# Rounds of one block of 256 queries in a windowed-attention and FFN kernel on eight cores

**Profiler page.** The page is one execution under the profiler, slowest core; times in us unless marked ns, Lnnn a source line. Parts: engine busy times, 40 slices in busy tenths (PEclk is TensorE's granted clock), DMA queues, the critical chain, the costliest instruction groups (busy, mean ns, idle before and its releaser), DMA issues.

```text
span 1384.2 us, 29912 instructions; the slowest of 8 cores (1367.3 to 1384.2 us)
## 1 busy us (share of the span) xinstructions
PE 1273.0 (92%) x11612; PEld 800.3 (58%) x11648; DVE 839.7 (61%) x1282; ACT 705.9 (51%) x1062; POOL 0.2 (0%) x4
## 2 busy tenths in 40 slices
PE   4999899899989989998998999899577999999996
PEld 3566655586755567775556777566343444444442
DVE  3645555655565565556556555657366776767764
ACT  3445355555645565554556555468353444444454
POOL 0000000000000000000000000000000000000000
PEclk9999899999999999999999999899888999999999
DMA  8410101301110120011011001024612221221001
GB/s 255 124 59 28 39 13 36 77 11 27 40 39 17 37 80 14 20 40 42 14 45 52 17 17 25 19 73 150 202 41 84 77 76 49 89 77 46 16 31 46
DMA packets 69100, 77.67 MB, mean 56 GB/s; under 512 B 21600, under 2 KB 55648, under 8 KB 68704
## 3 DMA queue, kind: packets, MB, share of 16 engines
q1 hardware_dynamic: 68960, 75.75, 18.9%
HBM read 54.76 MB, written 20.97 MB: 55 GB/s over the span
## 4 chain that ended last, share of the span: by engine, by line
PE 65%; DVE 16%; ACT 8%; issue 7%; DMA 2%; DVEq 1%; SPq 0%; ACTq 0%
PE pv L548 12%; PE pj L475 9%; PE pj L476 9%; PE pj L477 9%; PE sps L521 6%; PE pj L490 4%; PE pj L492 4%; PE pj L491 4%; PE pff L620 1%; PE pff L621 1%; PE pff L619 1%; DMA xr<-xq 1%; PE po L571 1%; PE po L572 1%; DVE tq L936 1%
## 5 line engine op out<-in xcount | busy, mean ns | idle before, releaser
L821 DVE TENSOR_TENSOR pl<-pf,ph 128x1024 bf16<-128x1024 f32 x160 | 190.4, 1222 | 48.5 <-ACT ph L667 46.6
L667 ACT ACTIVATE ph<-pf 128x1024 bf16<-128x1024 f32 x160 | 163.5, 1053 | 83.9 <-DVE pf L893 83.0
L755 ACT ACTIVATE pf<-sps,killb 128x1024 f32<-128x1024 f32 (+2 forms) x232 | 179.8, 846 | 6.4 <-DMA killb<-killb_hbm 2.7
L490 PE MATMUL pj<-wv_hi,xs 128*128 128x256 bf16 x608 | 169.1, 278 | 14.3 <-DVE vb L821 8.4
L491 PE MATMUL pj<-wv_lo,xs 128*128 128x256 bf16 x608 | 168.8, 278 | 0.0
L492 PE MATMUL pj<-wv_hi,xs 128*128 128x256 bf16 x608 | 168.8, 278 | 0.0
L475 PE MATMUL pj<-xs,wk_hi 128*128 128x512 bf16 x312 | 122.3, 392 | 31.7 <-DVE xs L821 13.0
L521 PE MATMUL sps<-qt,kt 64*128 64x256 bf16 (+1 forms) x2304 | 119.7, 252 | 4.0 <-ACT pf L755 2.2
L476 PE MATMUL pj<-xs,wk_hi 128*128 128x512 bf16 x312 | 122.1, 391 | 0.0
L477 PE MATMUL pj<-xs,wk_lo 128*128 128x512 bf16 x312 | 121.5, 389 | 0.0
L893 DVE TENSOR_TENSOR pf<-pf,mask 128x256 f32<-128x256 f32 (+1 forms) x192 | 90.7, 509 | 39.3 <-ACT pf L755 38.3
(11 more groups left out here) (136 smaller groups left out, 2197.2 us busy)
## 6 DMA issues: line engine op xcount, KB each, us to landing
xst<-xt SPq DMA_DIRECT2D x20, 512.0 KB, 8.1
xr<-xq SPq DMA_DIRECT2D x16, 512.0 KB, 3.9
out<-ot SPq DMA_DIRECT2D x16, 512.0 KB, 2.6
raw<-wk SPq DMA_DIRECT2D x8, 512.0 KB, 4.1
raw<-wvt SPq DMA_DIRECT2D x8, 512.0 KB, 5.1
raw<-wq SPq DMA_DIRECT2D x8, 512.0 KB, 5.3
wfr<-wf SPq DMA_DIRECT2D x16, 256.0 KB, 4.3
ctx_scr_hi<-cst_hi SPq DMA_DIRECT2D x64, 64.0 KB, 1.7
```

Source lines behind the costliest of these rows:

```text
L490: e.matmul(bank[:, 0:256], x_hi, w_hi[:, w], start=(kc == 0), stop=False)
L667: return e.activation(dst, src, AF.Identity, bias=bias, scale=1.0)
L755: ins = e.activation(dst[:, :, p0:p0 + n], src[:, :, p0:p0 + n], AF.Exp, bias=killb[:, key:key + 1], scale=1.0)
L821: sub = lambda o, a, b: e.tensor_tensor(o, a, b, op=ALU.subtract)
```

**Timings so far.**

| what | value |
|---|---|
| time, median of 3 runs | 1385.89 us (1384.08 to 1387.14) |
| span of the profiled execution | 1384.2 us (cores 1367.3 to 1384.2) |
| its mean granted clock | 0.966 (cores 0.966 to 0.972) |
| PE busy | 1273.0 us, 92% |
| PEld busy | 800.3 us, 58% |
| DVE busy | 839.7 us, 61% |
| ACT busy | 705.9 us, 51% |
| DMA | 77.67 MB, mean 56 GB/s |

**Computes.**

```python
# layer: x (2, 8192, 1024), 16 heads of 64, window 256
q = rope(x @ Wq.T + bq) / 8;  k = rope(x @ Wk.T + bk);  v = x @ Wv.T + bv
# queries in blocks of 256; block c sees the 768 keys from 256 before it to 256 behind it
valid = (y >= xq) & (y <= xq + 512) & (kpos >= 0) & (kpos < s)
probs = softmax(where(valid, q k^T, -inf));  ctx = probs v
x = layernorm(x + ctx @ Wo.T + bo)
# FFN: x and the weight quantised per 32 values to fp6 e2m3 with a scale, and scaled back
x = layernorm(x + xd @ wd.T + bias)
```

**Patch.** The rounds are now one block of 256 queries each: 64 rounds and one to drain. A round has three groups of 512, 512 and 256 columns for each head. All masked 128-column tiles of the block stand in group 0, so there is one multiplication by a mask of 512 columns per head in a round (three of 256, 128 and 128 columns before). The scores of a block are now six pieces of 128 queries and two of 256, where they were two of 128 and four of 256. Each piece has 3 score matmuls and 5 value matmuls per head.

Each engine has its own written sequence for a round in place of one shared list. PE runs groups 0 and 1, one chunk, group 2, then the values of the round before, then the remaining chunks. The three parts of the rotation of Wq on DVE (`turn`) stand in three successive rounds. Wo is split from round 5 on, one eighth every six rounds, spilled to DRAM and loaded back in round 54. Five output projections (3 before), three first layer norms (2) and two quantisations (1) stand in the last rounds, and the tail runs correspondingly further ahead. The tiles in SBUF get fixed addresses.

```diff
+GROUPS = (
+    ((0, 0, 128, 0), (1, 128, 128, 128), (4, 0, 128, 256), (5, 128, 128, 384)),
+    ((1, 0, 128, 0), (4, 128, 128, 128), (2, 0, 256, 256)),
+    ((3, 0, 256, 0),),
+)
+WIDE = (512, 512, 256)
-NEARLY_O = 3
+NEARLY_O, NEARLY_N, NEARLY_X = 5, 3, 2
...
     for c in range(1, NC):
-        extra[made["K", c, 0] - 3].append(("wk", c, 0))
-        extra[made["Q", c, 0] - 2].append(("wq", c, 0))
+        weights[made["K", c, 0] - 2].append(("wk", c, 0))
+        for i in range(3):
+            weights[made["Q", c, 0] - 5 + i].append(("turn", c, i))
+        weights[made["Q", c, 0] - 2].append(("wq", c, 0))
...
-    for k in range(8):
-        extra[last + k // 2].append(("wo", k))
+        weights[6 * k + 5].append(("wos", k))
...
+        # tensor engine
+        for n in range(NB + 1):
+            if n < NB:
+                scores(n, 0)
+                scores(n, 1)
+            for ev in CHUNKS[n][:1]:
+                project(ev)
+            if n in O_AT:
+                oproj(O_AT[n], 0)
+            if n < NB:
+                scores(n, 2)
+            if n >= 1:
+                weigh(n - 1)
+            for ev in CHUNKS[n][1:]:
+                project(ev)
+            if n in O_AT:
+                oproj(O_AT[n], 1)
...
+        # scalar engine
+        for n in range(NB + 1):
+            for ev in CHUNKS[n - 1][-1:] if n >= 1 else []:
+                split_chunk(ev)
+            if n < NB:
+                exponential(n, 0)
+                exponential(n, 1)
+                probs_hi(n, 0)
+                probs_hi(n, 1)
+            for ev in X_AT[n]:
+                split_x(ev)
+            if len(CHUNKS[n]) >= 2:
+                split_chunk(CHUNKS[n][0])
+            if n < NB:
+                exponential(n, 2)
+                probs_hi(n, 2)
+            if n >= 1:
+                inverse_sums(n - 1)
+            for ev in CHUNKS[n][1:-1]:
+                split_chunk(ev)
+            if n >= 1:
+                ctx_hi(n - 1)
...
+        # vector engine
+        def mask_probs(n):
+            g = 3 * n
+            e.wait_ge(s_exp, g + 1)
+            p = pf[g % 2][:].rearrange("p (h q) -> p h q", h=2)
+            e.tensor_tensor(p, p, mask[:].unsqueeze(1).broadcast_to([128, 2, 512]),
+                            op=ALU.mult).then_inc(s_mask, 1)
```

More of the change, by code:

```diff
@@ L48, in rope_tables, with bias_runs @@
     return np.stack([own, other]) * 0.125
[L51 to L70, removed]
+def bias_runs(b, j):
+    runs = []
+    for key, _, n, col in GROUPS[j]:
+        k = 2 * b + key
+        k = k if k in PADS else 5
+        if runs and runs[-1][2] == k:
+            runs[-1] = (runs[-1][0], runs[-1][1] + n, k)
+        else:
+            runs.append((col, n, k))
+    return runs
 def first_use(ev):
     kind, c, i = ev
+    last = NB - 10 + i + LEAD if c == NC - 1 else NB
     if kind == "K":
-        return 10 * c + max(0, 5 * (2 * i - 2)) // 4
+        return min(last, 8 * c + max(0, 2 * i - 2))
     if kind == "Q":
-        return 10 * c + 5 * 2 * i // 4
-    return 20 * c + 5 * max(0, (i - 4) // 2) // 4 + 1
+        return min(last, 8 * c + 2 * i)
+    return 16 * c + max(0, (i - 4) // 2) + 1
 def last_use(ev):
@@ L115, in spread @@
     rounds, done, line = [], 0.0, 0.0
-    for k in range(ROUNDS):
+    for k in range(NB):
         line += max([0.0] + [(d - line) / max(1, at - k + 1) for at, d in due])
@@ L121, in spread @@
             old = previous(ev)
-            if old is not None and last_use(old) > k:
+            if old is not None and last_use(old) >= k:
                 break
@@ L139, in program_order @@
     for c in range(1, NC // 2):
         for h in range(2):
-            extra[made["V", c, 0] - 3 + h].append(("wv", c, h))
+            weights[made["V", c, 0] - 2 + h].append(("wv", c, h))
     for k in range(16):
[L143 to L147, removed]
-    for k in range(8):
-        extra[last + k // 2].append(("wo", k))
-    for i in range(3):
-        extra[last + 2 + i].append(("ctx", i))
@@ L152, in program_order @@
[L152 to L185, removed]
+        weights[3 * k + 3].append(("wfa", k))
+        weights[3 * k + 4].append(("wfc", k))
+        chunks[3 * k + 5].append(("wt", k))
+    for k in range(8):
+        weights[6 * k + 5].append(("wos", k))
+    return chunks, weights
+CHUNKS, WEIGHTS = plan()
+PJ = {ev: n for n, ev in enumerate(FIRST + [ev for r in CHUNKS for ev in r])}
 NPJ = len(PJ)
-NEARLY = len([ev for ev in ORDER[:ORDER.index(("S", 0))] if ev[0] in CHUNKS])
@@ new lines @@
+X_ORDER = [("x", u, h) for u in range(2) for h in range(2)]
+X_ORDER = [("x", 0, 0), ("x", 1, 0), ("x", 0, 1), ("x", 1, 1)] + [
+    ("x", u, h) for u in range(2, NU) for h in range(2)]
+XE = {ev: n for n, ev in enumerate(X_ORDER)}
+XSLOT = [0, 1, 2, 0, 1, 2, 0, 1, 0, 1]
+OPENING = [("wk", 0, 0)] + X_ORDER[:4] + [FIRST[0], ("wv", 0, 0), ("wv", 0, 1)]
+for _i, _ev in enumerate(FIRST[1:]):
+    OPENING += [X_ORDER[4 + _i], _ev]
+    if _i == 2:
+        OPENING.append(("wq", 0, 0))
+X_LATE = X_ORDER[4 + len(FIRST) - 1:]
@@ L202, in last_of @@
+X_AT = [X_LATE[3 * n:3 * n + 3] for n in range(NB + 1)]
+O_AT = {NB - NEARLY_O + t: t for t in range(NEARLY_O)}
+Q_AT = {NB - 3: 0, NB - 1: 1}
+N_AT = {NB - NEARLY_O + t + 1: t for t in range(NEARLY_N)}
 def last_of(*kinds):
@@ L283, in build_nc @@
[L283 to L310, removed]
+    cn = enter(guards, "cn", [128, 256])
+    cst = [[enter(guards, f"cst_{s}{i}", [128, 256], BF16) for s in ("hi", "lo")] for i in range(2)]
+    rope_sb = [enter(guards, f"rope{i}", [128, 256]) for i in range(2)]
+    mask = enter(guards, "mask", [128, 512])
+    ones = enter(guards, "ones", [128, 64], BF16)
@@ new lines, in build_nc, with at @@
+    cs = enter(guards, "cs", [128, 16])
+    bcol = enter(guards, "bcol", [128, 32])
+    brot = enter(guards, "brot", [128, 8])
+    btmp = enter(guards, "btmp", [128, 8])
+    warm = enter(guards, "warm", [128, 1])
+    wfs = enter(guards, "wfs", [128, 48])
+    XS = 0
+    W = XS + NU * 8192
+    KQ = W + 34816
+    PF = KQ + 2 * 8192
+    PP = PF + 2 * 4096
+    KT = PP + 2 * 10240
+    QT = KT + KR * 2048
+    VT = QT + QR * 2048
+    END = VT + VR * 1024
+    TOP = END + 6144
+    def at(place, name, shape, dt=F32):
+        scope = []
+        if place:
+            enter(scope, f"below_{name}", [128, place], mybir.dt.uint8)
+        t = enter(scope, name, shape, dt)
+        assert place + shape[1] * (4 if dt == F32 else 2) <= TOP
+        leave(scope)
+        return t
@@ new lines, in build_nc @@
+    z1 = [at(XS + 65536 + 4096 * i, f"z1_{i}", [128, D]) for i in range(4)]
+    bob = at(VT + 20480, "bob", [128, D])
+    bfb = at(VT + 24576, "bfb", [128, D])
+    junk = at(VT + 28672, "junk", [128, D], BF16)
+    xd = at(END, "xd", [128, D])
+    xdh, xdl = [[None, None], [None, None]]
+    xdh[0] = at(END + 4096, "xdh0", [128, D], BF16)
+    tq, eq = [[at(p + q, f"{n}{i}", [128, D]) for i, p in enumerate((KQ + 8192, PF))]
+              for n, q in (("tq", 0), ("eq", 4096))]
+    xdl[0] = at(W + 32768, "xdl0", [128, D], BF16)
@@ L314, in build_nc @@
     leave(A)
+    B = []
+    pt = [[enter(B, f"pt_{s}{i}", [128, D], BF16, True) for s in ("hi", "lo")] for i in range(2)]
+    pff = enter(B, "pff", [128, D], F32, True)
+    po = enter(B, "po", [128, D], F32, True)
+    leave(B)
     def bank_of(n):
@@ L381, in build_nc @@
     s_wfsp = sem("wf_spilled")
+    s_wosp = sem("wo_spilled")
     s_csp = [sem(f"ctx_spilled{i}") for i in range(2)]
-    s_wst = [sem(f"wo_in{i}") for i in range(4)]
+    s_woin = sem("wo_in")
     s_wfin = sem("wf_in")
@@ L503, in transpose_wf, with project, scores @@
             ins.then_inc(s_pj, 1)
-        def scores(g):
+        def project(ev):
+            {"K": project_kq, "Q": project_kq, "V": project_v, "wt": transpose_wf}[ev[0]](ev)
+        def scores(n, j):
+            g = 3 * n + j
+            c, b = divmod(n, 8)
             if g >= 2:
@@ L527, in scores @@
-            ins.then_inc(s_sc, 1)
-        def weigh(g):
-            e.wait_ge(s_p, g + 1)
-            for st in range(2):
-                s = 2 * g + st
-                c, b, r = step_of(s)
-                q = 8 * c + b
-                first = s % 5 == 0
-                if first and q >= 2:
-                    e.wait_ge(s_cfree, q - 1)
-                for p0, n, key in segments(b, r):
+            qo = qslot(c, b // 2)
+            for key, p0, m, col in GROUPS[j]:
+                key += 2 * b
+                chunks_ready(("Q", c, b // 2), ("K", c, key // 4))
+                q0 = qo + (b % 2) * 256 + p0
+                k0 = kslot(c, key // 4) + (key % 4) * 128
+                for kx, qx in ((0, 0), (0, 512), (512, 0)):
+                    for h in range(2):
+                        r0 = 64 * h
+                        ins = e.matmul(
+                            sps[g % 2][:, h * 512 + col:h * 512 + col + m],
+                            kt[r0:r0 + 64, k0 + kx:k0 + kx + 128],
```

(221 more changed lines are left out.)

578 lines of the change are left out of this document (187 added, 391 removed).

**Predicted.** The prediction took PE to bound the kernel, with its stops and slow clock as what the change can move. It summed 1386 - 35 - 35 + 18 = 1334 us, between 1298 and 1375 us.

**Effect.** Run time went down by 3.8%.

The kernel after takes 1333.21 us (median of 4 runs, 1332.82 to 1333.96) against 1386.04 us before: a ratio of 0.9623, 95% interval 0.9609 to 0.9637, which is 53 us less. The cores of the profiled execution span 1323.1 to 1332.4 us. In some executions of any kernel the cores of one die show a lower clock and take some per cent longer; they are left out of the times and ratios.

A forecast was written before the change was run, and what follows sets the result against it.

The forecast's parts named there:

- steady attention: From 200 to 950 us: spreading Wq's rotation over three rounds saves 35 us of 55 us of PE stops and slow clock.
- passage to the tail: From 950 to 1060 us: moving Wo's split out of the last rounds saves 35 us of 46 us.
- narrow score pieces: PE's score matmuls: a 128-column pair costs roughly 0.08 us instead of 0.055 us, adding 18 us in 64 blocks.
- The end: The drain behind the last tile: it was to stay as before, with no term in the sum.
- The way to a slower kernel: Score banks: PE waits 1 us each round for a bank or chunk's split, time near 1415 us; chance of slower 0.13.

**Why the prediction was right in its sum and wrong in most of its terms.**

The main cause of the 53 us is that the rotation of Wq on DVE is spread over three rounds. With this change alone, made in the kernel before with its old rounds, groups and masks, the kernel took 1343.9 us, a ratio of 0.9681, which is 44 of the 53 us. (Gains below are ratios to the kernel before, times 1386 us.)

The time was forecast at 1334 us and measured at 1333.2 us. That it fits within 1 us is luck. The sum was 1386 - 35 (steady attention) - 35 (passage to the tail) + 18 (narrow score pieces). The runs give 44 us for the first, 9 us for the second together with all else that the change holds, and nothing measurable for the third. So the first term was 9 us too small, the second 26 us too large, and 18 us of cost did not come: the errors cancelled.

- **Steady attention: mechanism right, size too small.** The prediction said that PE bounds the kernel, that its stops come from the order of DVE's work and not its amount, and that spreading Wq's rotation takes them away, for 35 us. The run with the spreading alone bears the mechanism out. PE from 60 to 930 us, in the kernel before and with the rotation spread:

```profile
60.00:930.00 870.00, 825.27 (x8785) 566.70 (x8785) 508.47 (x776) 462.29 (x695) 0.00 (x0) 0.97 0.14 35
```

```profile
60.00:930.00 870.00, 851.85 (x9251) 583.73 (x9250) 535.98 (x817) 497.37 (x742) 0.00 (x0) 0.99 0.14 42
```

PE's idle time falls from 44.7 to 18.2 us, and the clock rises from 0.97 to 0.99, which is an estimated 17 us of 870. About half of the missing 9 us lies between 60 and 200 us, a stretch that the prediction left out (1.8 us of idle time and some 2.8 us of clock). It also laid all stops on the low part of the probabilities, by a sum of 36.2 us over the whole kernel. Only 13.8 us of that, three stops of seven, lie in the steady stretch; the other four stops ended with the split of a V chunk. The edit cured both kinds, since the same DVE work stood ahead of both.

- **The passage: wrong in mechanism, too large in size.** The step that failed was that moving Wo's split out of the last rounds frees the probabilities there, for 35 us. In the kernel before, the last of Wo's split on DVE was done at 961.4 us, and PE first stopped at 985 us. The 13.5 us stop came from DVE waiting 18.5 us for the residual rows. The load of these rows was held behind a small spill that stood behind a 2 MB load: with the 2 MB load moved away it was issued 9 us sooner, and DVE's wait fell to 12.9 us. The rest was the time of the transfers themselves. The 8.9 us stop stood behind the quantisation of a tile. With Wo left where it was, the 2 MB load moved behind the rows and the quantisation cut in two, PE's waits for probabilities fell from 22.5 to 10.5 us; the kernel took 1378.4 us, 9 us less, and on top of the spread rotation the same edits gave 5 us. The kernel after has both of these edits too. What moving Wo's split is worth was not tried alone; together with all else that the change holds beyond the three edits it is 3 us, barely told from zero.

- **The end gives part of it back.** In the kernel after the passage itself is much better, with an idle time of 15.5 against 31.1 us. But in its last 80 us PE is busy for 60.7 us at a clock of 0.90, where it was 65.7 us at 0.97: PE has run ahead with the output projections, and the last tiles have only the FFN to lay over DVE's quantisation. That is up to 5 us of idle time and 5.6 us of clock. That the run ahead is what thins the end was read from the traces and not tried alone. The prediction had the end stay as it was.

- **Idle time and clock were added as if they were separate.** The granted clock is low partly while PE stands still (0.69 in two microseconds with 0.06 us of work), and there it costs nothing. So the 46 us that the prediction saw in the passage, 31.1 us of idle time and 15 us of clock, were an overestimate from the start. How much too large is not worked out here.

- **Narrow score pieces, +18 us: wrong.** The prediction took 1.42 us for 15 pairs of score matmuls against 1.32 us by their columns, and laid the 0.10 us on the six pairs of 128 columns. Even so, 0.10 us on six pairs makes 0.072 us for each; it was rounded up to 0.08 us, and with 0.072 us the term is 13 us and not 18. The runs show that it is near 0. The 0.10 us was a fixed part of each group of scores: 18 narrow and 3 wide pairs take 1.51 us, 6 narrow and 9 wide pairs take 1.49 us. With two pieces of 128 queries and four of 256 put back in the kernel after, it took 1332.3 us against 1333.2 us, a difference inside the uncertainty. One group, which had both widths in it, could not separate a cost of narrow pairs from one of the group; a second group with another mix would have. The Trainium skill, "TensorE: Matmul & The Clock Gate", section "Back-to-back issue gap", puts a sustained stream at 128 columns at about 81 ns a matmul and an isolated one at 56 ns. By the 81 ns, and 0.11 us for a wide pair, 18 narrow and 3 wide pairs would take an estimated 1.79 us if each pair counts as one matmul; the trace has 1.51 us with the last pair's drain in it, so here the measurement stands against the 81 ns.

- **The way to a slower kernel did not come.** It was that PE waits for one of the two score banks for 1 us in each of 64 rounds. These waits are 5.6 us in 4 stops. With the rotation put back in one round they are 21.8 us in 10, and that kernel is 22 us slower than the kernel after: the way exists, but only behind the burst on DVE.

In all: 44 us by the rotation, some 5 us more by the order of transfers and of the quantisation, and 3 us, barely told from zero, for the rest of the change. What is open: against the kernel before with the first two, the kernel after has 13 us less idle time of PE and 11 us more busy time. Some cost of the new rounds thus lies in the matmul records themselves or in gaps that overlapping records hide; the wide pieces put back take 2.4 us of it away, and no run isolates the rest.

**What to carry to other kernels.**

A helper that is busy for 60% of the time (here DVE) can stop an engine at 92% (PE), if its sequence puts 11 us of work that nobody waits for yet ahead of 3 us that PE waits for. Look for stops that come back at regular intervals, read the late engine's own timeline ahead of one of them, and spread that work over the rounds before its deadline. Price each stop with the slow clock behind it, but do not count the slow clock while the engine stands still. Test a cost per piece on two groups with different mixes before it goes into a sum. Before a restructuring, try the one line that spreads the burst: here it brought five sixths of the gain, 44 of 53 us.

**What the hardware showed that was not expected.**

A pair of score matmuls with 64 rows each costs by its columns even at 128 columns: 42 matmuls (18 narrow pairs, 3 wide) in 1.51 us, against 30 (6 narrow, 9 wide) in 1.49 us. A stop of PE of 4.6 us is followed by some 5 us of work at half the clock, which costs an estimated 2.5 us more: with the rotation spread 44 us were gained where PE's idle time from 60 to 930 us fell by 26.5 us. Last, with a load of 2 MB that nobody waited for issued just ahead of a small spill, the load that waits for the spill left 8 us later (971.32 against 963.51 us), and with it every later load.
